# Expert groups of 2, 2, 4, 4 and 4 batches in place of four groups of 4, and another order of the steps on every engine

**Trace summary.** How to read it: one execution, slowest core, us unless ns; L and a number is a source line. 1 busy time by engine, 2 the same in 40 slices (tenths; PEclk the granted TensorE clock), 3 DMA queues, 4 the chain that set the end, 5 groups by cost and what they waited for, 6 DMA issues and landing times.

```text
span 380.8 us, 6456 instructions
## 1 busy us (share of the span) xinstructions
PE 344.1 (90%) x1808; PEld 285.4 (75%) x1808; DVE 268.0 (70%) x744; ACT 273.8 (72%) x578; POOL 243.6 (64%) x263
## 2 busy tenths in 40 slices
PE   1868695989899999999999999999999998999994
PEld 0655484968688888888878888878887786787883
DVE  6997799685689888489864797669874294448213
ACT  1443474532697888889778898768978894998992
POOL 2676646334267858677665767766678752798882
PEclk9975697555799999999999999999999999999999
DMA  7736565453104210140043200044100500000000
GB/s 197 190 101 155 149 161 156 118 126 77 50 3 101 66 52 3 49 103 0 12 79 94 66 2 1 9 133 107 34 1 2 149 23 0 1 29 0 2 0 28
DMA packets 32788, 25.05 MB, mean 66 GB/s; under 512 B 23057, under 2 KB 27377, under 8 KB 32754
## 3 DMA queue, kind: packets, MB, share of 16 engines
q1 hardware_dynamic: 32754, 24.64, 24.5%
HBM read 18.22 MB, written 6.41 MB: 65 GB/s over the span
## 4 chain that ended last, share of the span: by engine, by line
PE 69%; DVE 17%; issue 5%; ACT 3%; DMA 3%; SPq 1%; POOL 1%; DVEq 0%; ACTq 0%; POOLq 0%
PE bank_z L1275 7%; PE bank_y L1290 7%; PE bank_z L1277 7%; PE bank_z L1276 7%; PE bank_y L1292 7%; PE bank_y L1291 7%; PE bank_o L1231 5%; PE bank_m L1214 5%; PE bank_m L1303 3%; DVE smax L1029 2%; PE bank_s L1205 2%; DVE xn_mix L886 2%; PE bank_o L1235 2%; PE bank_m L1158 2%; PE bank_m L1159 2%
## 5 line engine op out<-in xcount | busy, mean ns | idle before, releaser
L601 POOL TENSOR_TENSOR hid_lo<-hid,hid_hi 128x512 fp32r<-128x512 f32 x128 | 166.0, 1305 | 62.5 <-ACT hid L798 59.8
L794 ACT ACTIVATE hid_hi<-bank_z,pk 128x512 fp32r<-128x512 f32 x128 | 88.7, 693 | 16.3 <-PE bank_z L1277 9.1
L798 ACT ACTIVATE hid<-bank_z,pk 128x512 f32<-128x512 f32 x128 | 88.5, 692 | 0.0
L1122 DVE SCALAR_TENSOR_TENSOR resid<-bank_m,gates,resid 128x128 f32<-128x128 f32 x128 | 36.0, 343 | 34.2 <-PE bank_m L1303 33.9
L1275 PE MATMUL bank_z<-x_hi,w_lo 128*128 128x512 f32 x128 | 56.0, 438 | 0.4 <-DVE x_lo L897 0.4
L1290 PE MATMUL bank_y<-hid_hi,w_lo 128*128 128x512 f32 x128 | 54.5, 426 | 0.4 <-ACT yT L811 0.4
L1277 PE MATMUL bank_z<-x_hi,w_hi 128*128 128x512 f32 x128 | 50.7, 396 | 0.0
L1276 PE MATMUL bank_z<-x_lo,w_hi 128*128 128x512 f32 x128 | 50.7, 396 | 0.0
L1292 PE MATMUL bank_y<-hid_lo,w_hi 128*128 128x512 f32 x128 | 50.6, 395 | 0.0
L1291 PE MATMUL bank_y<-hid_hi,w_hi 128*128 128x512 f32 x128 | 50.4, 394 | 0.0
L1231 PEld LDWEIGHTS bank_o<-vbd,probT 128*128 128x128 f32 x256 | 38.0, 211 | 2.3 <-ACT probT L776 0.8
(11 more groups left out here) (123 smaller groups left out, 665.7 us busy)
## 6 DMA issues: line engine op xcount, KB each, us to landing
k_stack<-k_spill SPq DMA_DIRECT2D x16, 308.0 KB, 3.8
w_raw<-w SPq DMA_DIRECT2D x16, 256.0 KB, 3.0
q_stack<-q_spill SPq DMA_DIRECT2D x8, 384.0 KB, 3.7
k_stack<-k_spill SPq DMA_DIRECT2D x16, 154.0 KB, 3.7
q_spill<-q_parts SPq DMA_DIRECT2D x8, 256.0 KB, 2.1
k_spill<-k_parts SPq DMA_DIRECT2D x64, 19.2 KB, 1.6
resid<-x SPq DMA_DIRECT2D x8, 128.0 KB, 5.4
q_spill<-q_parts SPq DMA_DIRECT2D x8, 128.0 KB, 2.0
```

Of the source, the lines that this page charges most:

```text
L601: nc.gpsimd.tensor_tensor(hid_lo[:, i % HIDS, 0:n], hid[:, i % HS, 0:n], hid_hi[:, i % HIDS, 0:n].bitcast(F32), ALU.subtract).then_inc(hid ...
L794: nc.scalar.activation(hid_hi[:, i % HIDS, 0:n], z, ACT.Relu, bias=bias)
L798: nc.scalar.activation(hid[:, i % HS, 0:n], z, ACT.Relu, bias=bias).then_inc(hid_ready, 1)
```

**Starting point.**

| what | value |
|---|---|
| time, median of 2 runs | 384.09 us (381.64 to 386.55) |
| the profiled execution: its own time, its span | 382.67 us, 380.8 us |
| busy share: PE, PEld, DVE, ACT, POOL | 90%, 75%, 70%, 72%, 64% |
| PE busy in 40 slices of 9.5 us, in tenths | 1868695989899999999999999999999998999994 |
| granted PE clock in the same slices | 9975697555799999999999999999999999999999 |
| one hid pass of ACT, 128x512 (L798), x128 | 692 ns |
| one q_parts copy of ACT, 128x256 (L743), x8 | 387 ns |
| chain that ended last, by engine | PE 69%, DVE 17%, issue 5%, ACT 3%, DMA 3% |

**Task.**

```python
x = x + attn(layernorm(x))     # k, v, r projections, scan over the 128 tokens, times sigmoid(r), @ wo
x = x + xattn(layernorm(x))    # 16 heads of 8, softmax over 77 keys, @ Wo
xt = layernorm(x).reshape(16 * 128, 128)
gates = entmax_bisect(xt @ Wr + br)                              # alpha 1.5, 8 experts
h = relu(einsum('td,edf->etf', xt, W1) + b1[:, None, :])         # all 8 experts, F = 512
y = einsum('etf,efd->etd', h, W2) + b2[:, None, :]
out = x + einsum('etd,te->td', y, gates)
```

**Modification.** The groups of the experts become 2, 2, 4, 4 and 4 batches. There are five groups, so 160 expert steps in place of 128; 64 of them work on 256 tokens in place of 512. Each is still six matmuls, each with its own load of 128x128 weights. The chunks of the mixing, the units of the attention, the transfers and the buffers keep their sizes. All lists of `PLACES` are other ones. The diff, with most of the lists left out and long ones cut to their first line:

```diff
--- before.py
+++ after.py
@@ -12,7 +12,7 @@
 
 P = 128
 B, T, C = 16, 128, 128
-SIZES = (4, 4, 4, 4)
+SIZES = (2, 2, 4, 4, 4)
 G = len(SIZES)
 START = [sum(SIZES[:g]) for g in range(G)]
 CHUNKS = (2,) * 8
...
     "sync": {
...
-        "load": (1, 3, 8, 9, 13, 16, 18, 19, 20, 21, 25, 28, 30, 32, 33, 37),
-        "keys": (6, 7, 15, 27, 31, 36, 43, 49, 51, 56, 58, 66, 68, 69, 73, 78),
...
-        "store": (76, 81, 82, 83),
+        "load": (0, 5, 7, 9, 12, 16, 19, 20, 21, 23, 24, 27, 33, 36, 37, 41),
...
+        "keys": (4, 6, 13, 26, 34, 38, 45, 49, 52, 56, 59, 60, 68, 72, 74, 79),
...
+        "store": (77, 81, 82, 83, 84),
...
     "gpsimd": {
...
-        "split": (8, 10, 11, 14, 15, 16, 19, 21, 23, 26, 29, 30, 31, 32, 36, 38),
...
-        "hidden": (41, 42, 43, 44, 45, 46, 48, 49, 51, 52, 54, 55, 56, 58, 59, 60, 61, 62, 64, 65, 68, 69, 70, 71,
...
+        "split": (7, 8, 11, 13, 17, 18, 19, 20, 22, 25, 26, 34, 46, 51, 60, 71),
...
+        "hidden": (30, 31, 32, 33, 35, 36, 37, 38, 41, 42, 44, 45, 48, 49, 50, 52, 53, 54, 57, 58, 59, 61, 62, 64,
...
     "scalar": {
...
-        "split": (12, 13, 19, 21, 29, 33, 34, 38, 49, 63, 66, 67, 78, 82, 97, 101),
...
-        "turn2": (65, 75, 89, 106, 144, 168, 197, 215, 264, 288, 330, 340, 396, 411, 457, 458),
-        "hidden": (112, 113, 114, 120, 121, 122, 129, 132, 141, 142, 145, 152, 153, 157, 158, 167, 170, 176, 179,
...
+        "split": (9, 15, 19, 20, 37, 38, 50, 51, 60, 66, 67, 76, 112, 121, 128, 162),
...
+        "turn2": (74, 75, 144, 146, 199, 219, 277, 279, 329, 374, 407, 417, 485, 509, 516, 523),
+        "hidden": (77, 78, 79, 80, 81, 82, 85, 86, 98, 101, 108, 109, 115, 120, 127, 129, 130, 133, 135, 141, 143,
...
     "tensor": {
-        "turn0": (0, 5, 10, 17, 84, 97, 300, 392),
...
-        "mixed": (12, 23, 70, 102, 189, 279, 373, 460),
...
-        "scores": (21, 22, 24, 25, 28, 29, 34, 36, 55, 56, 57, 59, 64, 65, 74, 77, 93, 94, 98, 99, 100, 111, 112,
...
-        "turn2": (54, 63, 79, 101, 147, 176, 210, 228, 289, 317, 368, 381, 448, 463, 525, 526),
-        "hidden": (105, 107, 109, 115, 118, 122, 125, 126, 132, 140, 148, 149, 154, 161, 163, 168, 169, 178, 183,
...
-        "router": (108, 236, 387, 533),
-        "down": (116, 117, 121, 124, 129, 135, 145, 146, 157, 158, 162, 166, 173, 177, 179, 181, 191, 199, 200, 202,
...
-        "gated": (141, 159, 180, 187, 206, 227, 251, 260, 281, 292, 314, 324, 350, 365, 379, 396, 415, 443, 457, 475,
...
+        "turn0": (0, 4, 9, 18, 19, 22, 87, 357),
...
+        "mixed": (13, 28, 101, 138, 227, 356, 419, 460),
...
+        "scores": (23, 24, 26, 27, 30, 32, 36, 40, 63, 64, 72, 74, 78, 79, 90, 92, 160, 162, 166, 168, 171, 174, 179,
...
+        "turn2": (59, 60, 139, 143, 206, 230, 299, 303, 360, 410, 453, 468, 548, 579, 591, 600),
+        "hidden": (61, 62, 65, 67, 69, 71, 76, 77, 82, 88, 98, 99, 106, 107, 111, 117, 123, 125, 131, 134, 135, 140,
...
+        "router": (66, 146, 306, 476, 605),
+        "down": (68, 70, 73, 75, 83, 85, 86, 94, 102, 103, 115, 116, 121, 127, 128, 132, 136, 137, 141, 142, 148,
...
+        "gated": (113, 120, 124, 149, 163, 195, 212, 216, 235, 261, 270, 297, 314, 322, 337, 343, 365, 373, 395, 404,
...
     "vector": {
...
-        "norm2": (89, 100, 118, 141, 166, 181, 205, 216, 249, 259, 290, 302, 337, 347, 373, 374),
...
-        "router": (151, 224, 307, 377),
...
-        "gates": (164, 243, 312, 380),
...
+        "norm2": (97, 100, 150, 151, 179, 195, 224, 228, 262, 295, 320, 335, 363, 373, 379, 384),
...
+        "router": (113, 156, 234, 344, 389),
...
+        "gates": (129, 174, 241, 350, 391),
...
```

More of the change, by code:

```diff
@@ L117 @@
     "sync": {
-        "replicate": (0, 2, 4, 5, 11, 23, 34, 39, 40, 46, 48, 55, 59, 61, 62, 65),
-        "load": (1, 3, 8, 9, 13, 16, 18, 19, 20, 21, 25, 28, 30, 32, 33, 37),
-        "keys": (6, 7, 15, 27, 31, 36, 43, 49, 51, 56, 58, 66, 68, 69, 73, 78),
-        "stack": (10, 12, 22, 29, 35, 42, 44, 50, 52, 57, 60, 67, 70, 74, 75, 80),
-        "query": (14, 24, 38, 45, 53, 63, 71, 77),
-        "ask": (17, 26, 41, 47, 54, 64, 72, 79),
-        "store": (76, 81, 82, 83),
+        "load": (0, 5, 7, 9, 12, 16, 19, 20, 21, 23, 24, 27, 33, 36, 37, 41),
@@ L125 @@
+        "replicate": (1, 2, 3, 8, 17, 18, 29, 31, 32, 43, 44, 51, 57, 61, 64, 67),
+        "keys": (4, 6, 13, 26, 34, 38, 45, 49, 52, 56, 59, 60, 68, 72, 74, 79),
+        "stack": (10, 11, 22, 30, 35, 39, 46, 50, 53, 58, 62, 66, 69, 73, 75, 80),
+        "query": (14, 25, 40, 47, 54, 63, 70, 76),
+        "ask": (15, 28, 42, 48, 55, 65, 71, 78),
+        "store": (77, 81, 82, 83, 84),
     },
     "gpsimd": {
-        "stats0": (0, 1, 2, 3, 5, 7, 17, 20),
-        "exponent": (None, 4, None, None, None, 9, None, None, None, 18, None, None, None, 28, None, None, None, 37,
-            None, None, None, 63, None, None, None, 106, None, None, None, 132, None, None),
@@ L130 @@
-        "denominator": (6, 13, 24, 35, 53, 80, 110, 134),
-        "split": (8, 10, 11, 14, 15, 16, 19, 21, 23, 26, 29, 30, 31, 32, 36, 38),
-        "stats1": (12, 22, 33, 40, 66, 92, 120, 146),
-        "stats2": (25, 27, 34, 39, 50, 57, 67, 75, 91, 99, 112, 119, 137, 142, 160, 161),
-        "hidden": (41, 42, 43, 44, 45, 46, 48, 49, 51, 52, 54, 55, 56, 58, 59, 60, 61, 62, 64, 65, 68, 69, 70, 71,
[5 rows of a table removed]
-        "support": (47, 89, 126, 174),
+        "stats0": (0, 1, 3, 4, 5, 10, 23, 40),
+        "exponent": (None, 2, None, None, None, 9, None, None, None, 15, None, None, None, 16, None, None, None, 43,
+            None, None, None, 101, None, None, None, 119, None, None, None, 137, None, None),
@@ L141 @@
+        "denominator": (6, 14, 24, 29, 73, 110, 128, 144),
+        "split": (7, 8, 11, 13, 17, 18, 19, 20, 22, 25, 26, 34, 46, 51, 60, 71),
+        "stats1": (12, 21, 47, 63, 93, 126, 145, 158),
+        "stats2": (27, 28, 55, 56, 79, 85, 105, 106, 122, 138, 151, 156, 178, 186, 191, 194),
+        "hidden": (30, 31, 32, 33, 35, 36, 37, 38, 41, 42, 44, 45, 48, 49, 50, 52, 53, 54, 57, 58, 59, 61, 62, 64,
[7 rows of a table added]
+        "support": (39, 67, 115, 166, 207),
     },
     "scalar": {
-        "turn0": (0, 8, 17, 28, 95, 104, 272, 347),
@@ L151 @@
[L151 to L158, removed]
@@ L159 @@
-        "turn_heads": (60, 64, 86, 100, 135, 146, 183, 204, 252, 271, 314, 332, 389, 397, 455, 456),
-        "turn2": (65, 75, 89, 106, 144, 168, 197, 215, 264, 288, 330, 340, 396, 411, 457, 458),
-        "hidden": (112, 113, 114, 120, 121, 122, 129, 132, 141, 142, 145, 152, 153, 157, 158, 167, 170, 176, 179,
[6 rows of a table removed]
-        "down": (125, 126, 127, 128, 147, 148, 149, 150, 159, 160, 161, 162, 172, 173, 174, 175, 189, 190, 191, 192,
[6 rows of a table removed]
+        "turn0": (0, 7, 14, 30, 32, 39, 97, 325),
+        "key": (1, 11, 24, 34, 71, 231, 304, 343),
@@ new lines @@
+        "value": (2, 17, 18, 35, 94, 267, 306, 363),
+        "receptance": (3, 21, 25, 36, 73, 275, 307, 352),
+        "exp": (4, 5, 6, 10, 16, 22, 23, 28, 29, 31, 33, 62, 63, 64, 70, 72, 116, 117, 132, 142, 264, 266, 276, 278,
+            316, 317, 328, 333, 354, 364, 365, 380),
+        "keys": (8, 12, 13, 55, 68, 113, 161, 208, 215, 281, 293, 319, 370, 406, 416, 454),
+        "split": (9, 15, 19, 20, 37, 38, 50, 51, 60, 66, 67, 76, 112, 121, 128, 162),
+        "turn1": (26, 61, 134, 185, 239, 338, 392, 431),
@@ new lines @@
+        "query": (27, 65, 140, 195, 246, 339, 394, 440),
+        "scores": (40, 41, 42, 43, 48, 49, 53, 54, 83, 84, 92, 93, 95, 106, 110, 111, 170, 171, 174, 176, 177, 180,
+            184, 186, 226, 229, 232, 233, 240, 245, 250, 251, 282, 283, 295, 296, 308, 310, 326, 327, 357, 362, 371,
+            372, 378, 379, 388, 395, 415, 418, 428, 429, 442, 443, 455, 456, 471, 472, 479, 480, 494, 496, 510, 511),
+        "turn_probs": (44, 45, 46, 47, 52, 56, 57, 58, 91, 96, 99, 100, 107, 114, 118, 119, 173, 175, 178, 179, 182,
+            183, 187, 196, 230, 234, 235, 238, 248, 252, 254, 255, 285, 286, 298, 299, 314, 315, 330, 332, 366, 367,
+            376, 377, 385, 391, 396, 402, 423, 424, 433, 444, 447, 457, 459, 461, 478, 481, 493, 495, 499, 501, 513,
+            514),
@@ L175 @@
+        "turn_heads": (59, 69, 122, 131, 188, 200, 260, 263, 309, 346, 401, 412, 466, 490, 506, 517),
+        "turn2": (74, 75, 144, 146, 199, 219, 277, 279, 329, 374, 407, 417, 485, 509, 516, 523),
+        "hidden": (77, 78, 79, 80, 81, 82, 85, 86, 98, 101, 108, 109, 115, 120, 127, 129, 130, 133, 135, 141, 143,
[7 rows of a table added]
+        "down": (87, 88, 89, 90, 102, 103, 104, 105, 123, 124, 125, 126, 136, 137, 138, 139, 148, 149, 150, 151, 156,
[7 rows of a table added]
     },
     "tensor": {
-        "turn0": (0, 5, 10, 17, 84, 97, 300, 392),
@@ L178 @@
[L178 to L181, removed]
-        "mixed": (12, 23, 70, 102, 189, 279, 373, 460),
-        "turn1": (15, 37, 76, 119, 207, 294, 386, 470),
-        "query": (16, 39, 78, 128, 214, 297, 389, 472),
```

(93 more changed lines are left out.)

**After the run.** The edit saved 3.1% of the run time.

| | before | after |
|---|---|---|
| time, median | 386.92 us (10 runs) | 373.52 us (11 runs) |
| ratio, with its 95% interval | | 0.9687 (0.9625 to 0.9748) |
| span of the profiled execution | 380.8 us | 371.8 us |
| mean granted clock of it | 0.922 | 0.949 |
| busy PE, DVE, ACT, POOL | 344.1, 268.0, 273.8, 243.6 us | 336.8, 272.5, 284.9, 248.8 us |

The kernel is 3.1% faster, about 12 us. Executions that a lower clock made more than 1.5% longer than the fastest of their kernel are left out of the ratio, so it is a little nearer to 1 than the quotient of the medians. The two profiled executions differ by 9.0 us in span: the one of the kernel before was among its faster ones.

A forecast was written before the change was run, and what follows sets the result against it. The prediction took TensorE to bound the kernel from 100 us on, and chains through the other engines and its clock before that. Its sum was 382.7 - 13 + 6 = 376 us, range 368 to 387.

The forecast's parts named there:

- The room between 60 and 100 us: Between 60 and 100 us TensorE's work at full clock was put at 18.9 us of 40, so about half was free.
- The gain of 13 us: Experts starting near 70 us instead of 99.92 use 13 of about 16 us of room between 30 and 100 us.
- The cost of narrow matmuls, 6 us: In the two groups of two, 384 matmuls at 0.13 us instead of 0.115 each add 6 us.
- The rival that priced them by their recorded weight load: 256-token matmuls no faster than their 188 ns weight load: cost 28 us, time about 397 us; slower by over 2%: 0.15.
- ScalarE's cost, 5 us: On ScalarE, 41 ns more for each of 128 passes, 5 us, mostly in its own idle time.

**Why the prediction was right in its cause, and wrong in three sizes.**

The prediction said 376 us, 7 us less than the 382.7 us of the single execution that it started from. Measured were 373.52 us against 386.92, a ratio of 0.9687 (0.9625 to 0.9748), so about 12 us less. That 376 is as near to 373.5 as it is, is partly luck: the change was forecast 5 us too small, and the starting time lay 4 us below the median of ten.

**The main cause is that the experts of the first two batches are done in a stretch where TensorE had room, and are missing where it had none.** The first expert matmul starts at 71.6 us in place of 99.9. By 100 us TensorE has done 60.1 us of work, counted at full clock, in place of 50.8. Behind 100 us its busy time fell from 271.5 to 262.0 us, and the stretch from 280.8 to 271.8 us, which is the whole 9.0 us between the two profiled spans. Both halves of this were tried in the old kernel with its old groups and orders. That the place is nearly free: 82 extra wide matmuls (19.0 us of work) between the norm of batch 1 and the first expert step cost 3.2 us, and with 41 of them (9.5 us) the kernel was even 4.3 us faster. That the work pays where it leaves: with 18 steps of the first group cut to half their tokens on all three engines, TensorE's share of which is 12.4 us, the kernel took 0.9797 (0.9731 to 0.9862) of its time, 7.9 us less. That is about two thirds of the gain.

**The room between 60 and 100 us was mostly clock.** The prediction took half of the stretch as room, since PE was busy 33.4 of 40 us at clocks of 0.54 and 0.59, and expected dense work to bring the clock back. It did: from 80 to 100 us the granted clock was 1.00 after and 0.59 before, so the engine went from mostly the lower of its two levels, 1.2 GHz, to the upper one, 2.4 GHz, with the expert matmuls of 71.6 us and later. TensorE was busy 19.3 of these 20 us after and 17.5 before, with nearly twice the work. Over the whole execution it was busy 7.3 us less with about the same work, and idle only 1.7 us less. The clock in this stretch follows the added matmuls in the other runs as well: from 80 to 100 us the profiles of four old-order kernels without added matmuls have 0.50, 0.53, 0.59 and 0.59, and those of five with 41 or 82 added ones have 0.83, 0.98, 0.98, 1.00 and 1.00. The Trainium skill, TensorE: Matmul & The Clock Gate, Part 1, says the array's default state is the throttled one and that activity releases it. The release agrees with these runs; the default state can't be seen here, as the profiles give 1.00 for the first 20 us, in which TensorE was busy for 9 to 11 us.

**The gain of 13 us was about right in size, but the prediction let TensorE alone set the time behind 100 us.** The two profiles give 9 to 10 us of moved work, the ratio and the measured price of the narrow steps together 14 to 15 us. The step of the prediction that did not hold is that work taken off TensorE there is saved in full. With 54 wide matmuls of the first group left out, 12.5 us of TensorE work, and the other engines unchanged, the kernel took 0.996 (0.9908 to 1.0012) of its time, 1.5 us less. That is too low a price, since in its profile the experts started 5 us later by a lower clock ahead of them, which the missing matmuls can't have caused. From the first expert matmul to the end the profile is 4.7 us shorter than that of the old kernel (276.2 against 280.9 us), with TensorE idle 14.5 us in place of 9.3; with 41 extra matmuls ahead it is 6.5 us shorter. With the half steps, in which ScalarE and GpSimd do less too, it is 6.1 us shorter, and 9.1 us with the 41 extra ones. So 10 to 11 us less of busy TensorE gave 5 to 6.5 us alone, and 6 to 9 us in whole steps: a busy share of 97% meant that TensorE was the tightest of several engines, not that the others had slack. That the change gains the more because it moves whole steps fits this, but each of these lengths rests on one profile, so it is not shown beyond doubt.

**The cost of narrow matmuls, 6 us, was nearly nothing for TensorE.** The prediction estimated 0.13 us for each of the 384. They follow each other by 0.117 us at full clock (71.78, 71.90, 72.01 us), half of the wide ones' 0.232 to within 0.001 us, so 384 x 0.001 = 0.4 us. The rival that priced them by their recorded weight load, 188 ns, would have made 397 us; the loads at 72 us are still recorded with 190 ns, and the matmuls follow each other faster than that, so the loads overlap.

**ScalarE's cost, 5 us, was half of what it is.** The prediction took 387 ns for a pass of 256 columns from a plain copy, and left the 5 us out of its sum as mostly idle time. The passes of the experts read a bias from a tile and take 480 ns against 689 for 512 columns, and ScalarE's busy time rose by 11.1 us (273.8 to 284.9). The Trainium skill, ScalarE: Activation LUTs, on what a table load costs, gives 280 ns + 0.833 ns per column with such a bias and 186 ns + 0.833 without: an estimate by it is 493, 706 and 399 ns. The trace agrees within about 3%, with 480, 689 and 387. The narrow matmuls and passes together were priced in the old kernel, with every step of its first group done in two halves: 1.0066 (1.0011 to 1.0122), 2.5 us. With 2.5 in place of 6 us the prediction's sum would have been 372 us.

**What stays open** is the last third, about 4 us. Two things can hold it. The clock alone is worth something: the old kernel with 41 extra matmuls that nothing reads was 1.1% faster (0.9888, 0.9835 to 0.9942) than without them, at a mean granted clock of 0.940 to 0.955 in place of 0.899 to 0.922. Beside the 54 missing matmuls they brought 0.981 against 0.996; beside the half steps they brought nothing (0.9821 against 0.9797), so it is not shown that this share adds to the other. The rest may be the new orders: half steps and extra matmuls together, which copy the change's shift of load in the old orders, stopped at 0.9821. The new orders did not carry the gain in the run that had them with groups of four, which took 401.65 us, but most of that loss was idle time of TensorE, 22 us behind 100 us, at joints that the joining of the groups most likely made. The new orders with the early start held back and well-laid joints, and the early start in the old orders, were not tried.

**What to carry to other kernels.**

Where an engine is saturated late and has room early, look for the dependence that keeps the late work out, and cut its first unit small enough to start early: here two batches in place of four moved the start by 28 us, at a price of 2.5 us. Weigh the room by busy time times granted clock, since busy time alone showed 84% where half was free. Before work is priced on the engine that is 97% busy, look at the next busiest one: of 10 to 11 us less busy time on TensorE, matmuls taken away alone saved 5 to 6.5 us, whole steps 6 to 9 us. And before two kernels are compared over a stretch, cut it at the same event and not at the same time: here the start of the experts scattered by 6 us where nothing had been changed, and hid two thirds of what the missing matmuls were worth.

**What was unexpected of the hardware.**

A kernel that does more can be faster: 41 matmuls (9.5 us at full clock) that nothing reads, laid ahead of the first expert step, made it 4.3 us faster, and 82 of them 3.2 us slower. The mean granted clock was 0.940 to 0.955 with the 41 and 0.899 to 0.922 without.

256-token fp32r matmuls with a new 128x128 weight for each cost half of the 512-token ones at full clock (0.117 and 0.232 us), and 0.21 to 0.22 us at half clock. In the same execution both levels stand 3 us apart, at 72 and at 75 us.
